# Second graph layer: turned weights masked on GpSimd for every other chunk, copied out by ScalarE

## What was changed

- Chunks no longer run on along the rows of the triangle; each full chunk is four blocks of one row that lie in one accumulating bank, and the shorter pieces at the diagonal are packed two to a chunk. Still 34 chunks.
- VectorE does the subtraction of `weights` in every pair; GpSimd does none.
- For the odd chunk of each pair but the last two (`by_pool`), ScalarE copies the turned blocks from PSUM bank 3 to SBUF as the last step of its pair (`copy_turned`), and GpSimd masks them there, in place. VectorE keeps the even chunks.
- TensorE turns an odd chunk after `wt_copied` of the odd chunk before it, where it waited for VectorE's masking of it.
- The rings of masked weights get 8 chunks (were 6 and 4), and the sums lag by 6 pairs (was 5).

```diff
@@ -29,8 +29,8 @@
 KAPPA = 1.0 - UMAX * UMAX
 DMIN = 1e-9
 ALPHA = 0.2
-R = {"dist": 8, "prod": 4, "inv_s": 8, "atn": 4, "w": 4, "w_up": 6, "w_lo": 4}
-LOG_LAG, W_LAG, LO_LAG, SUM_LAG = 2, 3, 4, 5
+R = {"dist": 8, "prod": 4, "inv_s": 8, "atn": 4, "w": 4, "w_up": 8, "w_lo": 8}
+LOG_LAG, W_LAG, LO_LAG, SUM_LAG = 2, 3, 4, 6
 
 F32 = mybir.dt.float32
 BF16 = mybir.dt.bfloat16
@@ -40,16 +40,50 @@
 ACT = mybir.ActivationFunctionType
 X = mybir.AxisListType.X
 
-TRI = [(j, i) for j in range(T) for i in range(j, T)]
-CHUNKS = [TRI[c:c + TC] for c in range(0, len(TRI), TC)]
+def blocks_of(j, g):
+
+    return [(j, i) for i in range(max(j, TC * g), TC * g + TC)]
+
+
+def chunks_of(rows):
+
+    full, rest = [], []
+    for j in rows:
+        for g in range(j // TC, NC):
+            piece = blocks_of(j, g)
+            if len(piece) == TC:
+                full.append(piece)
+            else:
+                rest.append(piece)
+    packed = []
+    while rest:
+        piece = rest.pop(0)
+        other = next(q for q in rest if len(q) + len(piece) == TC)
+        rest.remove(other)
+        packed.append(piece + other)
+    return full, packed
+
+
+UPPER_FULL, UPPER_REST = chunks_of(range(T // 2))
+LOWER_FULL, LOWER_REST = chunks_of(range(T // 2, T))
+CHUNKS = UPPER_FULL + UPPER_REST + LOWER_FULL + LOWER_REST
 NCH = len(CHUNKS)
 NB = NCH // 2
 BATCHES = [CHUNKS[2 * b] + CHUNKS[2 * b + 1] for b in range(NB)]
 
 
-def on_vector(b):
-
-    return b % 2 == 1 or b == NB - 1
+
+
+def by_pool(c):
+
+    return c % 2 == 1 and c // 2 < NB - 2
+
+
+def lower_count(c):
+
+    return sum(by_pool(k) == by_pool(c) for k in range(c + 1))
+
+
 HALF_DONE = 1 + max(c for c, chunk in enumerate(CHUNKS) if any(j < T // 2 for j, i in chunk))
 
 CAST = {"g": (0, 2, 5, 6, 13, 14, 15), "v": (3, 4), "a": (1, 7, 8, 9, 10, 11, 12)}
@@ -77,7 +111,7 @@
     for s, (j, i) in enumerate(chunk):
         if i == j and not diagonal:
             continue
-        if out and out[-1][2] == j and out[-1][0] + out[-1][1] == s:
+        if out and out[-1][2] == j and out[-1][0] + out[-1][1] == s and out[-1][3] + out[-1][1] == i:
             out[-1][1] += 1
         else:
             out.append([s, 1, j, i])
@@ -172,8 +206,8 @@
         names = """x_in w_in const_set cast_g cast_a cast_v var_ready std_ready feat_ready tr_ready ht_ready
         rep_ready k_rounded q_rounded k_less q_less part_ready gmax_ready gmax_read mcol_ready mrow_ready mrow_set score_ready
         exp_ready masked_v masked_g prod0_ready prod0_read ut_ready t0_ready pad_set brow_ready brow_set held_ready
-        t1_ready xt_ready xa_ready gram_ready p_ready invs_ready un_ready ln_ready atn_ready
-        w_ready wt_ready wlo_ready wup_ready sum1_done step lift_ready lift2_ready wa_ready wh_ready wh_read wh_set
+        t1_ready xt_ready xa_ready gram_ready p_ready invs_ready un_ready un_late ln_ready
+        w_ready wt_ready wt_copied wlo_v wlo_g wup_ready sum1_done step lift_ready lift2_ready wa_ready wh_ready wh_read wh_set
         best_ready bt_ready m_ready rows_ready row1_set row2_set aggt_ready aggt_set aggt_back z_ready zm_ready pe_ready
         absent_ready far_set sum2_done elu_ready elu_exp ln5_ready h3_ready parts_ready sum3_ready sum3_read y_ready out_done
         norm_a norm_b tanh_a tanh_b wa_set xa_late less_set wup_late mask_ready coef_x along_x diff_ready dist_ready eps_set own_read kpart_ready x_late w_late xc_ready uc_ready sq_ready first_var first_std first_feat c_in ht_pad""".split()
@@ -268,11 +302,6 @@
                     pool.wait_ge(S["invs_ready"], b + 1)
                     nc.gpsimd.tensor_tensor(two("dist", b), two("dist", b), two("inv_s", b), ALU.mult)\
                         .then_inc(S["un_ready"], 1)
-                b = p - LOG_LAG
-                if 0 <= b < NB and not on_vector(b):
-                    pool.wait_ge(S["ln_ready"], b + 1)
-                    nc.gpsimd.tensor_tensor(two("atn", b), two("atn", b), two("dist", b), ALU.subtract)\
-                        .then_inc(S["atn_ready"], 1)
                 b = p - W_LAG
                 if 0 <= b < NB - 1:
                     pool.wait_ge(S["w_ready"], b + 1)
@@ -281,6 +310,14 @@
                     for s, n, j, i in runs(BATCHES[b], True):
                         nc.gpsimd.tensor_tensor(two("w_up", b)[:, s * P:(s + n) * P], two("w", b)[:, s * P:(s + n) * P],
                                                 mask8[:, j, i * P:(i + n) * P], ALU.mult).then_inc(S["wup_ready"], 1)
+                b = p - 1 - LO_LAG
+                if b >= 0 and by_pool(2 * b + 1):
+                    c = 2 * b + 1
+                    pool.wait_ge(S["wt_copied"], b + 1)
+                    for s, n, j, i in runs(CHUNKS[c], False):
+                        turned = one("w_lo", c)[:, s * P:(s + n) * P].rearrange("p (t i) -> p t i", t=n)
+                        last = nc.gpsimd.tensor_tensor(turned, turned, mask8[:, i:i + n, j * P:(j + 1) * P], ALU.mult)
+                    last.then_inc(S["wlo_g"], 1)
 
 
         wup_count = [0]
@@ -421,9 +458,12 @@
                 nc.scalar.activation(two("inv_s", k), two("prod", k), ACT.Exp, scale=-0.5)\
                     .then_inc(S["invs_ready"], 1)
 
-            def log_plus(b, k):
-
-                act.wait_ge(S["un_ready"], b + 1)
+            def log_plus(b, k, late=False):
+
+                if late:
+                    act.wait_ge(S["un_late"], 1)
+                else:
+                    act.wait_ge(S["un_ready"], b + 1)
                 nc.scalar.activation(two("atn", k), two("dist", k), ACT.Ln, bias=half_col[:, 1:2])\
                     .then_inc(S["lift2_ready"], 1)
 
@@ -437,6 +477,11 @@
 
                 act.wait_ge(S["diff_ready"], c + 1)
                 nc.scalar.activation(one("dist", k), one("dist", k), ACT.Relu).then_inc(S["dist_ready"], 1)
+
+            def copy_turned(b, k):
+
+                act.wait_ge(S["wt_ready"], 2 * b + 2)
+                nc.scalar.copy(one("w_lo", 2 * k + 1), ps[:, 3, :]).then_inc(S["wt_copied"], 1)
 
             def pair(p, k):
 
@@ -446,24 +491,32 @@
                 log_minus(p - LOG_LAG, (k - LOG_LAG) % 4)
                 distance(2 * p + 1, 2 * k + 1)
                 inverse_root(p, k)
+                act.wait_ge(S["sum1_done"], 2 * p - 14)
+                copy_turned(p - LO_LAG, k)
 
             act.wait_ge(S["eps_set"], 1)
-            for p in range(4):
+            for p in range(8):
                 distance(2 * p, 2 * p)
+                if p > 3:
+                    act.wait_ge(S["w_ready"], p - 3)
                 if p >= LOG_LAG:
                     log_plus(p - LOG_LAG, p - LOG_LAG)
                     log_minus(p - LOG_LAG, p - LOG_LAG)
                 distance(2 * p + 1, 2 * p + 1)
                 inverse_root(p, p)
-            with act.Fori(4, NB - NB % 4, 4) as p0:
+                if p >= LO_LAG:
+                    copy_turned(p - LO_LAG, p % 4)
+            with act.Fori(8, NB - NB % 4, 4) as p0:
                 for k in range(4):
                     pair(p0 + k, k)
             for p in range(NB - NB % 4, NB):
                 pair(p, p % 4)
             for p in range(NB, NB + LOG_LAG):
                 act.wait_ge(S["w_ready"], p - 3)
-                log_plus(p - LOG_LAG, (p - LOG_LAG) % 4)
+                log_plus(p - LOG_LAG, (p - LOG_LAG) % 4, late=p == NB + LOG_LAG - 1)
                 log_minus(p - LOG_LAG, (p - LOG_LAG) % 4)
+                act.wait_ge(S["sum1_done"], 2 * p - 14)
+                copy_turned(p - LO_LAG, p % 4)
 
             def take_sums(h):
 
@@ -823,7 +876,7 @@
                         m = min(k, TC - i % TC)
                         last = add_to(i, m, feat[:, j, :], one("w_up", c)[:, s * P:(s + m) * P])
                         s, k, i = s + m, k - m, i + m
-                pe.wait_ge(S["wlo_ready"], c + 1)
+                pe.wait_ge(S["wlo_g" if by_pool(c) else "wlo_v"], lower_count(c))
                 for s, (j, i) in enumerate(CHUNKS[c]):
                     if i != j:
                         last = add_to(j, 1, feat[:, i, :], one("w_lo", c)[:, s * P:(s + 1) * P])
@@ -833,7 +886,7 @@
 
                 pe.wait_ge(S["w_ready"], c // 2 + 1)
                 if c >= 2:
-                    pe.wait_ge(S["wlo_ready"], c - 1)
+                    pe.wait_ge(S["wt_copied" if by_pool(c - 2) else "wlo_v"], lower_count(c - 2))
                 last = None
                 for s, (j, i) in enumerate(CHUNKS[c]):
                     if i != j:
@@ -853,7 +906,7 @@
                 last.then_inc(S["aggt_back"], 1)
 
             for p in range(NB + SUM_LAG):
-                if p == NB + 3:
+                if p == NB + 4:
                     sums_back(0)
                 if p >= SUM_LAG:
                     sums(2 * (p - SUM_LAG))
@@ -1247,10 +1300,7 @@
                         one("w_lo", b)[:, s * P:(s + n) * P].rearrange("p (t i) -> p t i", t=n),
                         ps[:, 2 + b % 2, s * P:(s + n) * P].rearrange("p (t i) -> p t i", t=n),
```

(17 more changed lines are left out.)

## What the kernel has to compute

```python
def _mobius_add(x, y):
    x2 = jnp.sum(x * x, axis=-1, keepdims=True)
    y2 = jnp.sum(y * y, axis=-1, keepdims=True)
    xy = jnp.sum(x * y, axis=-1, keepdims=True)
    num = (1.0 + 2.0 * xy + y2) * x + (1.0 - x2) * y
    den = 1.0 + 2.0 * xy + x2 * y2
    return num / jnp.maximum(den, EPS)

def _logmap(y, x):
    u = _mobius_add(-x, y)
    un = jnp.clip(jnp.linalg.norm(u, axis=-1, keepdims=True), EPS, 1.0 - 1e-05)
    return 2.0 / _lambda_x(x) * jnp.arctanh(un) * (u / un)

mask = adj > 0
logs = jax.vmap(lambda xi: _logmap(x, xi))(x)
v = jnp.sum(jnp.where(mask[..., None], logs, 0.0), axis=1)
return _expmap(v, x)
```

## Where the time went without the edit

| what | value |
|---|---|
| median of 3 runs | 529.48 us (529.02 to 529.91) |
| the profiled execution | 530.87 us |
| its span | 529.1 us |
| mean granted TensorE clock | 0.944 of full speed |
| TensorE matmuls busy | 452.4 us (86%) |
| VectorE busy | 371.5 us (70%) |
| ScalarE busy | 276.9 us (52%) |
| GpSimd busy | 159.3 us (30%) |

### One profiled run, no edit

The page is one execution under the profiler, slowest core; times in us unless marked ns, Lnnn a source line. Parts: engine busy times, 40 slices in busy tenths (PEclk is TensorE's granted clock), DMA queues, the critical chain, the costliest instruction groups (busy, mean ns, idle before and its releaser), DMA issues.

```text
span 529.1 us, 6160 instructions
## 1 busy us (share of the span) xinstructions
PE 452.4 (86%) x2332; PEld 213.1 (40%) x2332; DVE 371.5 (70%) x580; ACT 276.9 (52%) x328; POOL 159.3 (30%) x108
## 2 busy tenths in 40 slices
PE   6887999999999998807898888885758699999997
PEld 1322222333333334504556656562336313122597
DVE  7779867221101046678999999997999998678575
ACT  3496866432223113486678767705885384645310
POOL 2616655400000002167788889820000000000000
PEclk9978999999999999956999999988898699999999
DMA  8993000000000000000000000000000000000001
GB/s 323 424 420 156 1 1 0 1 0 1 0 1 0 1 0 1 1 1 1 1 0 1 0 2 0 1 1 1 0 1 0 0 0 1 2 1 1 1 1 40
DMA packets 4171, 18.37 MB, mean 35 GB/s; under 512 B 1200, under 2 KB 1840, under 8 KB 2096
## 3 DMA queue, kind: packets, MB, share of 16 engines
q1 hardware_dynamic: 3696, 17.93, 8.3%
q10 hardware_dynamic: 448, 0.07, 0.1%
HBM read 17.47 MB, written 0.52 MB: 34 GB/s over the span
## 4 chain that ended last, share of the span: by engine, by line
PE 53%; DVE 33%; ACT 5%; issue 4%; POOL 4%; DMA 1%; ACTq 0%; DVEq 0%; POOLq 0%
PE ps L697 21%; DVE big L1423 7%; PE ps L808 5%; PE ps L935 4%; PE ps L667 3%; PE ps L996 3%; DVE ps L1453 3%; PE ps L797 3%; DVE big L1259 3%; PE ps L939 2%; PE ps L926 2%; DVE big L1286 2%; DVE big L1267 2%; DVE rowmax L1148 2%; PE ps L657 2%
## 5 line engine op out<-in xcount | busy, mean ns | idle before, releaser
L697 PE MATMUL ps<-big,ht 128*64 128x512 f32 x384 | 84.3, 594 | 0.0
L797 PE MATMUL ps<-big 128*128 128x512 f32 (+3 forms) x92 | 38.8, 538 | 25.1 <-DVE big L1273 25.0
L808 PE MATMUL ps<-big,feat 128*66 128x128 f32 (+3 forms) x368 | 59.8, 320 | 0.0
L1167 DVE TENSOR_TENSOR ht<-ps,st 128x512 f32<-128x512 f32 x6 | 4.2, 692 | 69.6 <-PE ps L710 69.6
L269 POOL TENSOR_TENSOR big<-big 128x1024 f32<-128x1024 f32 x16 | 43.0, 2688 | 30.6 <-ACT big L421 30.5
L808 PEld LDWEIGHTS ps<-big,feat 128*66 128x66 f32 x368 | 44.5, 141 | 18.7 <-issue 15.1
L513 ACT ACTIVATE big<-ps,st 128x1024 f32<-128x1024 f32 x32 | 35.6, 1114 | 30.0 <-PE ps L926 30.0
L697 PEld LDWEIGHTS ps<-big,ht 128*64 128x64 f32 x384 | 26.9, 137 | 51.3 <-issue 51.3
L1453 DVE SCALAR_TENSOR_TENSOR ps<-big,st 128x1024 f32<-128x1024 f32 x32 | 41.3, 1293 | 7.8 <-ACT big L513 7.0
L1148 DVE TENSOR_REDUCE rowmax<-ps 128x1 f32<-128x1024 f32 x32 | 37.9, 1220 | 10.2 <-PE ps L657 10.1
L359 ACT ACTIVATE big<-ps 128x512 f32 (+1 forms) x64 | 35.5, 595 | 16.6 <-PE ps L667 11.0
(11 more groups left out here) (248 smaller groups left out, 806.6 us busy)
## 6 DMA issues: line engine op xcount, KB each, us to landing
big<-in_adj_t SPq DMA_DIRECT2D x16, 1024.0 KB, 21.6
xs<-in_x SPq DMA_DIRECT2D x2, 256.0 KB, 3.4
out<-xs SPq DMA_DIRECT2D x4, 128.0 KB, 1.8
idf<-in_ident ACTq DMA_DIRECT2D x1, 64.0 KB, 3.4
w_sb<-in_w SPq DMA_DIRECT2D x1, 32.0 KB, 18.9
bias_sb<-in_bias SPq DMA_DIRECT2D x1, 32.0 KB, 18.5
sel_sb<-in_sel ACTq DMA_DIRECT2D x1, 2.0 KB, 3.7
wkq<-in_w_k ACTq DMA_DIRECT2D x1, 2.0 KB, 6.7
```

Of the source, the lines that this page charges most:

```text
L697: last = nc.tensor.matmul(ps[h * D:(h + 1) * D, 6 + n % 2, :], src, attn[:, j, c * CH:(c + 1) * CH], start=(j == 0), stop=(j == T - 1))
L797: last = nc.tensor.matmul(gram_bank(c)[:, s * P:(s + k) * P], xa[:, j * P:(j + 1) * P], xt[:, i * P:(i + k) * P], start=True, stop=True)
L808: return nc.tensor.matmul(ps[0:AUG, bank, (i % TC) * P:(i % TC + k) * P], src, w, start=first, stop=True, skip_group_check=True)
```

## Measured

| what | before | after |
|---|---|---|
| median of four runs | 529.50 us (529.02 to 529.91) | 585.33 us (584.13 to 586.12) |
| span of the profiled execution | 529.1 us | 582.3 us |
| mean granted TensorE clock | 0.944 | 0.896 |
| VectorE busy | 371.5 us | 368.7 us |
| GpSimd busy | 159.3 us | 155.0 us |

A forecast was written before the change was run, and what follows sets the result against it. The prediction took a ring of VectorE, ScalarE's late copy and TensorE to bound the kernel: about ten turns at 3.0 us more, 30 us, plus 3 us of lagging sums, less under 1 us, giving 562 us, range 546 to 576.

The forecast's parts named there:

- the load hardly moves: VectorE in the loop: loses one masking (about 0.6 us) a pair, gains a subtraction every other pair, so its load hardly moves.
- the ring: Loop from one odd chunk's product to the next, through VectorE, ScalarE's late copy and TensorE: 10.4 us in place of 7.03.
- The rival: Copies come early enough that the ring doesn't bind; VectorE sheds 0.6 us in some twelve pairs, about 522 us; faster 0.07.
- the term of the ring: Longer turns of the loop: 3.0 us each, closing about ten times with sums in it, 30 us.
- The terms for ScalarE: In each turn, the wait from VectorE's product to the end of ScalarE's exponential, ahead of the copy: 2.2 us.
- the copy (0.6 us planned, 0.57 measured): ScalarE's copy of the turned odd chunk out of its bank, added to each turn of the ring: 0.6 us.
- the turning of four blocks: TensorE's turning of the odd chunk, ahead of the next gram: half of 1.12 us of turnings added to each turn.
- a lower clock: TensorE, waiting more, might be granted a lower clock, which would push the time up; no size given.
- the sums that lag one pair further: End of the kernel: one more pair's sums left behind the last turning, 3 us.
- what the new chunks and subtractions give back: Fewer and longer runs from the new chunks give back under 1 us; no gain was put on subtractions.

## Review

### Why the direction was right and the size was wrong

**The main cause.** The change costs 55.8 us. Of these 28.3 are an order that makes TensorE wait in each of eleven turns of the loop, 23.4 are the lower clock at which TensorE works behind these waits, and the rest, some 4 us, lies outside the eleven turns. ScalarE copies a turned chunk out of its PSUM bank at the end of its pair, behind the logarithm and the exponential, which wait for VectorE's second product. TensorE needs the bank for its next turning (the transposes of finished weights), and that turning is written ahead of the next gram. So one ring runs product, logarithm, exponential, copy, turning, gram, sums, gram, hold, product. TensorE waited 47.2 us in 13 waits for the copy. With the copy moved ahead of the logarithm, and nothing else moved, those waits shrank to 0.2 us and the time fell from 585.3 to 543.2 us. With VectorE masking all turned chunks and no copy at all it was 530.7 us, next to 529.9 us for the kernel before.

**Right: the load hardly moves, the order decides.** The prediction said that VectorE's load would stay, and that the ring would bind. VectorE was busy 371.5 us before and 368.7 us after, while it waited 59.6 us for grams. The rival, that the copies come early enough and the time falls to about 522 us, didn't happen. Its price was off too: with the copy moved early the time was 543.2 us, slower than before.

**Wrong: the term of the ring, 3.0 us a turn and 30 us in all.** The forecast was 562 us, the time 585.3. The term measured 49.7 us over eleven turns (130.2 us in place of 80.5), so 4.5 us each. The terms for ScalarE (2.2 us planned, 2.14 from the start of the logarithm to the copy) and the copy (0.6 us planned, 0.57 measured) were right. Missed was what the wait does to TensorE behind it: after about 3.9 us idle, the turning of four blocks took 1.08 us where 0.56 us had been put in, the gram 1.71 us where 0.86 us is seen at full clock, and the sums up to 4.9 us where 3.46 us is. The granted clock was 0.50 in the turning and the gram, and 0.67 in the sums that took 4.9 us. Over the eleven turns it was 0.77, where it was 0.99 before. Ten of the eleven grams behind a wait took 1.71 or 1.72 us. The prediction named a lower clock as a thing that could push the time up, but gave it no price in the sum, and the top of its range, 576 us, was below the 585.3 us measured. With matmuls put into each wait so that TensorE stays busy, the time was 561.9 us, eleven turns took 108.8 us (248.59 to 357.41, 28.3 us more than before), and the turn at full clock took 10.1 us, where 10.4 us had been summed. So the order costs 28.3 us in these turns, near the 30 us forecast, and the half clock behind the waits is another 21.4 us in them, and 23.4 us of the 55.8 in the whole time.

The Trainium skill, in "TensorE: Matmul & The Clock Gate", Part 1, says that the array runs at 1.2 GHz after it has been idle and at 2.4 GHz when it has been kept busy. By that rule the trace agrees: 0.50 behind the waits, 0.99 over the eleven turns once the gaps were filled. One wait of 3.83 us was an exception, with 1.00 behind it.

**The tail: right for the lag, and luck in the changed kernel.** The prediction put 3 us on the sums that lag one pair further, behind the last turning. Take the stretch from the sixteenth pair's logarithm to the end of the last sums. With the longer lag and its rings alone put into the kernel before, it was 33.0 us (326.94 to 359.90) in place of 29.9, and the whole time rose by 4.2 us. In the changed kernel it grew by 3.9 us. But with VectorE masking all turned chunks, and lag, chunks and subtractions as in the changed kernel, it was 30.3 us (327.83 to 358.17). So some 3.5 of the 3.9 us came with the copied chunks, which the prediction did not count here: GpSimd masked such a chunk until 401.29 us, and the sums started at 401.33.

**Too small: what the new chunks and subtractions give back.** Lag, chunks and subtractions together cost 0.8 us, and the lag alone 4.2 us. If such costs add up, chunks and subtractions give back some 3.4 us, where under 1 us was put in for the chunks. Most of it lies in the tail: 30.3 us with all three, 33.0 us with the lag alone. They were not run one by one, so which of them does it stays open.

**A second cost that the ring covered.** With the copy early, the kernel was still 12.5 us slower than without copies. VectorE's subtractions and products then took 56.5 us in place of 43.9. The longest turns were those in which these steps ran into GpSimd's maskings and products. VectorE was rid of 8.6 us of masking at the same time, so its busy time rose by 7.2 us, and the mean granted clock over the eleven turns was 0.91 in place of 0.96. How the 12.5 us divide among these no run here shows. In the changed kernel itself the subtractions and products took 43.6 us: in its waits VectorE had started ahead of GpSimd each time, and its two steps took 1.22 and 1.23 us in every one of the eleven turns.

### What to carry to other kernels

When a bank's reader is moved to another engine, look where the release stands in that engine's order, and at what the waiting engine has behind it: here 0.57 us of copy cost 49.7 us over eleven turns, 28.3 of them by the order alone, because it stood behind 2.2 us of other work and ahead of a gram. Walk the ring once with the durations of the rows, and if it makes TensorE idle for some microseconds in each turn, price what follows at half clock too. Before work goes to an engine with spare time, look also at what the busy engine does beside it in the same memory: here even the early copy, with GpSimd's masking, left the kernel 12.5 us slower than no copy.

### What the runs showed of the hardware

- TensorE's granted clock can fall and rise in each turn of a loop: 0.93 in the stretch of a wait, 0.50 in the 2.8 us behind it, 1.00 behind that. In other turns it rose only within the sums (mean 0.67 to 0.75 in those that took 4.5 to 4.9 us). The same idle time didn't always do it: after 3.83 us idle ahead of 309.76 us the clock stayed at 1.00, and three transposes took 0.52 us.
- VectorE and GpSimd held each other up when GpSimd worked in SBUF and VectorE had two operands there. VectorE's product took 3.27 us, where 1.22 us is the median, beside GpSimd's of 2.40 us, and ended 1.08 us after it; in the changed kernel GpSimd's took 2.87 us where it started under VectorE's product, and it took 2.40 us in the kernel with the early copy where it started first. VectorE's 128x512 steps with one operand in PSUM and one in SBUF took 0.67 to 0.69 us in every instance of the kernel with the early copy. The Trainium skill, in "SBUF — State Buffer", section "Who interferes with whom", says that a VectorE instruction with two SBUF inputs contends with a GpSimd instruction that reads SBUF, and that one with at most one such input, outside the modes in which VectorE uses two ports, doesn't. The trace agrees on both, with the numbers just given.
